# A fused Mamba-2 layer and feed-forward product: another order of projection tiles, of loads at the batch change and of the last step's work

## What was changed

The order of the projection tiles becomes gates first, with two x tiles in slot 6. The SiLU of x, B and C is done in two parts (low x with B and C in slot 6, high x in slot 7), and that of the raw gates in slot 6. GpSimd's order in a slot becomes mask, decayed x, skip. At the batch change the input comes back in four pairs of pieces, each with a semaphore of its own, and the weight loads of the next slot are issued after the first pair. In the last step output weight rows 2 to 7 have buffers of their own (in the other `xs`) and are loaded together; the sign matrix goes to `wraw` in slot `LAST`, its low part is made by GpSimd; the tokens are only centred ahead of the product (by ScalarE for the first six blocks), and the reciprocal root is multiplied in with the scale behind it. Block 6 is turned between the halves of an output product, and the last block's product, addition and store are done in two halves.

```diff
-SLOT_TILES = ("xg", "xg", "xx", "xx", "xx", "BCg", "ggg", "gg")
+SLOT_TILES = ("gg", "gg", "xx", "xx", "xx", "BCg", "xxg", "gg")
...
+CONVS = [t for t in TILES if t != "g"]
+CONV_TILE = [{"x": CONVS[:n].count("x"), "B": XT, "C": XT + 1}[t] for n, t in enumerate(CONVS)]
+LAST_LOW_X, LAST_BC = CONV_TILE.index(HT - 1), CONV_TILE.index(XT + 1)
 RAW_GATES = TILES[:FIRST_TILE[X_SILU_SLOT]].count("g")
...
-        sign_raw, fn = gate[LAST_FREE][:, 0:KT], gate[LAST_FREE][:, KT:KT + 2]
+        sign_last, fn = gate[LAST_FREE][:, 0], gate[LAST_FREE][:, KT:KT + 2]
+        sign_raw = [wraw[:, kt] for kt in range(RING)] + [sign_last]
...
+        def o_raw(s, c):
+            return xs[LAST_FREE][:, c - 2] if s == STEPS - 1 and c >= 2 else oraw[:, c % 2]
         def fn_tokens(f):
...
         LAST = NSLOT - SLOTS
         FFN_NORM = [LAST + 1 + f for f in range(B * U - 2)] + [NSLOT, NSLOT + 1]
-        FFN_TURN = [q + 1 for q in FFN_NORM]
-        FFN_MUL = [min(q + 2, NSLOT + 2) for q in FFN_NORM]
         END = NSLOT + 2
-        def feed_forward(sl, norm, turn, mul):
+        LATE = B * U - 2
+        FFN_TURN = [q + 1 for q in FFN_NORM[:LATE]] + [NSLOT, END]
+        FFN_MUL = [q + 2 for q in FFN_NORM[:LATE]] + [NSLOT + 1, END]
+        FFN_ADD = FFN_MUL[:LATE] + [END, END]
...
                 if sl.q0 == (G - 1) * SLOTS:
                     sp.wait_ge(proj_mm, PT * G)
-                    sp.dma_start(flat(hThi[:, :, :]).bitcast(F32), hT_d[0]).then_inc(hT_ld, 16)
-                    sp.dma_start(flat(hTlo[:, :, :]).bitcast(F32), hT_d[1]).then_inc(hT_ld, 16)
-                load_w(sl.at(1))
+                    for kt in range(KT):
+                        if kt == 1:
+                            load_w(sl.at(1))
+                        cols = slice(kt * T, (kt + 1) * T)
+                        sp.dma_start(hThi[:, kt].bitcast(F32), hT_d[0][:, cols]).then_inc(hT_ld[kt], 16)
+                        sp.dma_start(hTlo[:, kt].bitcast(F32), hT_d[1][:, cols]).then_inc(hT_ld[kt], 16)
+                if sl.q0 != (G - 1) * SLOTS:
+                    load_w(sl.at(1))
...
                 to = sl.at(1) if k == SLOTS - 1 else sl
-                if to.cur and to.q0 >= SLOTS and k in (SLOTS - 1, 0, 1):
+                if sl.q0 == LAST:
+                    sp.wait_ge(y_lo, START + LAST)
+                    sp.wait_ge(y_sq, START + LAST)
+                    for c in range(2, XT):
+                        sp.dma_start(o_raw(STEPS - 1, c), ow_d[(G - 1) * XT + c]).then_inc(o_last_ld[c - 2], 16)
+                if to.cur and to.q0 >= SLOTS and k in (SLOTS - 1, 0, 1) and sl.q0 < LAST:
                     for c in {SLOTS - 1: range(0, 2), 0: range(2, 6), 1: range(6, XT)}[k]:
                         sp.wait_ge(o_lo, to.s * XT + c - 1)
                         sp.dma_start(oraw[:, c % 2], ow_d[group(to, 0) * XT + c]).then_inc(o_ld[c % 2], 16)
+                if sl.q0 == LAST:
+                    sp.wait_ge(w_lo, PT * STEPS)
+                    sp.dma_start(wraw[:, 0:RING], sign_d[0:RING * P].rearrange("(k p) o -> p k o", p=P)).then_inc(sign_ld, 16)
                 if sl.q0 == LAST + 1:
                     sp.wait_ge(y_gated, START + LAST)
-                    sp.dma_start(sign_raw, sign_d.rearrange("(k p) o -> p k o", p=P)).then_inc(sign_ld, 16)
+                    sp.dma_start(sign_last, sign_d[RING * P:KT * P]).then_inc(last_ld, 16)
             walk(slot)
-            for n in range(B * U):
+            for n in range(B * U - 1):
                 sp.wait_ge(ffn_up, n + 1)
                 sp.dma_start(out_d[n // U, (n % U) * P:(n % U + 1) * P, :], acc[:, n // U, n % U]).then_inc(out_st, 16)
-            sp.wait_ge(out_st, 16 * B * U)
+            for half in range(2):
+                cols = slice(half * H // 2, (half + 1) * H // 2)
+                sp.wait_ge(ffn_up, B * U + half)
+                sp.dma_start(out_d[B - 1, (U - 1) * P:T, cols], acc[:, B - 1, U - 1, cols]).then_inc(out_st, 16)
+            sp.wait_ge(out_st, 16 * (B * U + 1))
...
+            def input_loaded(kt):
+                pe.wait_ge(hT_ld[kt], 32)
...
-                           input_ready if sl.q0 == -SLOTS and j == 0 else None).then_inc(proj_mm, 1)
...
                 pe.wait_ge(o_lo, sl.s * XT + (hf + 1) * HT)
                 pe.wait_ge(y_lo, START + sl.n() + 1)
                 if hf == 0:
                     pe.wait_ge(acc_up, START + u_done)
+                def half_done(j):
+                    if j == HT // 2:
+                        between(sl)
                 last = split3(out_ps[:], lambda j: yhi[:, j], lambda j: ylo[:, j], lambda j: ohi[:, hf * HT + j],
-                              lambda j: olo[:, hf * HT + j], HT, hf == 0, hf == 1)
+                              lambda j: olo[:, hf * HT + j], HT, hf == 0, hf == 1, half_done if between else None)
                 last.then_inc(out_mm, 1)
...
-                pe.wait_ge(x_silu, 3 * sl.s + 3)
+                pe.wait_ge(x_silu, 3 * sl.s + (2 if sl.k == 0 else 3))
...
+            def multiply_last(f):
+                tok = fn_tokens(f)
+                for half in range(2):
+                    cols = slice(half * H // 2, (half + 1) * H // 2)
+                    out = (y_ps, st_ps)[half][:, cols]
+                    rows = [(sign_part(whi, hThi, kt)[:, half] if kt == RING else whi[:, kt, cols],
+                             sign_part(wlo, hTlo, kt)[:, half] if kt == RING else wlo[:, kt, cols]) for kt in range(KT)]
+                    pe.wait_ge(ffn_hi, f + 1)
+                    for kt in range(KT):
+                        for i in range(2):
+                            pe.matmul(out, hThi[:, kt, tok], rows[kt][i], start=kt == 0 and i == 0, stop=False)
+                    pe.wait_ge(ffn_lo, f + 1)
+                    for kt in range(KT):
+                        last = pe.matmul(out, hTlo[:, kt, tok], rows[kt][0], start=False, stop=kt == KT - 1)
+                    last.then_inc(ffn_mm, 1)
...
-                    for stage in (out_project, sum_squares) if sl.k == 2 or sl.q0 >= LAST else (sum_squares, out_project):
-                        if stage is out_project or sl.k % 2 == 0:
-                            stage(sl.at(-1))
+                    if sl.q0 == NSLOT:
+                        def between(done):
+                            sum_squares(done)
+                            turn(LATE)
+                        out_project(sl.at(-1), between)
+                    else:
+                        for stage in (out_project, sum_squares) if input_late or sl.k == 2 or sl.q0 >= LAST else (sum_squares, out_project):
+                            if stage is out_project or sl.k % 2 == 0:
+                                stage(sl.at(-1))
                 if input_late:
                     project(sl, sl.tiles())
...
-            feed_forward(Slot(END), None, turn, multiply)
+            turn(B * U - 1)
+            multiply_last(B * U - 1)
...
             def leave_projection(sl, j):
                 p, c = 1 - sl.par, KIND_INDEX[j]
+                if IS_CONV[j]:
...
                 act.wait_ge(proj_mm, PT * (sl.s + 1) + j + 1)
                 if sl.q0 == 0:
-                    act.wait_ge(dt_tr, B)
...
-            def silu_x(sl):
+            def silu_low_x(sl):
                 p = 1 - sl.par
-                for h in range(2):
-                    act.wait_ge(taps, last_tap(sl.s + 1, (h + 1) * HT - 1))
-                    v = xs[p][:, h * HT:(h + 1) * HT]
-                    act.activation(v, v, ACT.Silu).then_inc(x_silu, 1)
+                act.wait_ge(taps, last_tap(sl.s + 1, LAST_LOW_X))
+                v = xs[p][:, 0:HT]
+                act.activation(v, v, ACT.Silu).then_inc(x_silu, 1)
+                act.wait_ge(taps, last_tap(sl.s + 1, LAST_BC))
+                act.activation(bc[p][:], bc[p][:], ACT.Silu).then_inc(x_silu, 1)
+            def silu_high_x(sl):
+                v = xs[1 - sl.par][:, HT:XT]
                 act.wait_ge(taps, last_tap(sl.s + 1, CONV - 1))
-                act.activation(bc[p][:], bc[p][:], ACT.Silu).then_inc(x_silu, 1)
+                act.activation(v, v, ACT.Silu).then_inc(x_silu, 1)
             def silu_gate(sl):
...
-                    act.wait_ge(o_ld[c % 2], 16 * (sl.s * (XT // 2) + c // 2 + 1))
+                    if sl.s == STEPS - 1 and c >= 2:
+                        act.wait_ge(o_last_ld[c - 2], 16)
+                    else:
...
                                    scale=par[sl.par][:, PAR_N + c:PAR_N + c + 1]).then_inc(o_hi, 1)
-            def split_sign():
-                act.wait_ge(sign_ld, 16)
+            def split_sign(kts):
                 act.wait_ge(proj_mm, PT * STEPS)
-                for kt in range(KT):
-                    act.activation(sign_part(whi, hThi, kt), sign_rows(sign_raw, kt), ACT.Copy).then_inc(sign_hi_up, 1)
+                for kt in kts:
+                    if kt < RING:
+                        act.wait_ge(sign_ld, 16)
+                    else:
```

(155 more changed lines are left out.)

29 lines of the change are left out of this document (13 added, 16 removed).

## The computation

```python
x = hidden_states                                   # [2, 512, 512] fp32
proj = layernorm(x) @ in_proj_w.T                   # gate 8192, xBC 8192 + 2*8*128, dt 128
gate, xBC, dt = split(proj)
xBC = silu(depthwise_causal_conv(xBC, taps=4) + conv_b)
x_, Bm, Cm = split(xBC)                             # 128 heads x 64; 8 groups of B, C of 128
dt = clip(softplus(dt + dt_bias), 0.001, 100); A = -arange(1, 129)
# per head, chunks of 128 tokens, cs = cumsum(dt * A) inside the chunk
Y = (C B^T * exp(cs_l - cs_s) * causal) @ (x_ * dt) + C @ carried_state * exp(cs) + x_ * D
yg = Y * silu(gate)
out = yg * rsqrt(mean(yg^2 over the group of 1024) + 1e-5) * norm_w
x = x + out @ out_proj_w.T
x = x + (layernorm(x) @ sign) * softplus(scale)     # sign [512, 512]
```

## Baseline

| what | value |
|---|---|
| time, median of 3 (lowest to highest) | 1662.12 us (1659.9 to 1662.4) |
| profiled execution, its own time | 1659.8 us |
| its span in the profile | 1658.0 us |
| PE busy (matmul) | 1612.6 us, 97% |
| DVE busy | 1369.8 us, 83% |
| ACT busy | 1167.9 us, 70% |
| POOL busy | 1043.2 us, 63% |
| granted PE clock, mean | 0.994 |

### Its profile

The page is one execution under the profiler, slowest core; times in us unless marked ns, Lnnn a source line. Parts: engine busy times, 40 slices in busy tenths (PEclk is TensorE's granted clock), DMA queues, the critical chain, the costliest instruction groups (busy, mean ns, idle before and its releaser), DMA issues.

```text
span 1658.0 us, 28685 instructions
## 1 busy us (share of the span) xinstructions
PE 1612.6 (97%) x9812; PEld 1285.8 (78%) x9812; DVE 1369.8 (83%) x1973; ACT 1167.9 (70%) x2339; POOL 1043.2 (63%) x1039
## 2 busy tenths in 40 slices
PE   6989999999999999998999999999999999999888
PEld 5767778787787878776787777878777787877676
DVE  6779696988969698894978969697896969889696
ACT  4676868678686876867677686867868687786752
POOL 2366676766767676674767667576676767667452
PEclk9999999999999999999999999999999999999999
DMA  3742332433333343333434333343333324333221
GB/s 120 210 137 90 113 124 94 137 110 119 115 110 112 108 127 106 133 115 124 134 105 129 101 118 121 100 138 105 115 115 111 124 96 134 111 122 109 77 102 38
DMA packets 104718, 191.08 MB, mean 115 GB/s; under 512 B 28544, under 2 KB 31744, under 8 KB 104064
## 3 DMA queue, kind: packets, MB, share of 16 engines
q1 hardware_dynamic: 104576, 189.26, 35.6%
HBM read 183.45 MB, written 5.77 MB: 114 GB/s over the span
## 4 chain that ended last, share of the span: by engine, by line
PE 92%; DVE 2%; ACT 2%; issue 1%; POOL 1%; DMA 1%; SPq 0%; DVEq 0%; ACTq 0%; POOLq 0%
PE proj_ps L409 47%; PE out_ps L409 21%; PE y_ps L532 8%; PE st_ps L545 6%; PE y_ps L537 5%; PE xT_ps L508 3%; PE xT_ps L495 1%; PE misc_ps L515 1%; DMA oraw<-in_ow 1%; POOL wlo L781 0%; PE misc_ps L514 0%; DVE olo L1052 0%; SPq L324 0%; ACT seg L701 0%; ACT ohi L714 0%
## 5 line engine op out<-in xcount | busy, mean ns | idle before, releaser
L781 POOL TENSOR_TENSOR wlo<-wraw,whi 128x512 fp32r<-128x512 f32 x288 | 368.3, 1297 | 195.1 <-ACT whi L624 195.0
L409 PE MATMUL proj_ps<-hThi,whi 128*128 128x512 f32 x1152 | 465.9, 404 | 8.5 <-POOL wlo L781 5.3
L409 PE MATMUL proj_ps<-hThi,wlo 128*128 128x512 f32 x1152 | 452.3, 393 | 0.0
L409 PE MATMUL proj_ps<-hTlo,whi 128*128 128x512 f32 x1152 | 451.0, 391 | 0.0
L701 ACT ACTIVATE seg<-seg,dtcs 128x128 f32<-128x128 f32 x1024 | 312.7, 388 | 95.7 <-POOL seg L813 95.7
L841 POOL TENSOR_TENSOR sq<-ysq 128x256 f32<-128x256 f32 x128 | 117.6, 919 | 324.5 <-ACT ysq L682 324.5
L1006 DVE SCALAR_TENSOR_TENSOR xs<-proj_ps,par,xs 128x511 f32<-128x511 f32 (+2 forms) x384 | 286.0, 745 | 24.2 <-ACT xs L651 15.2
L409 PEld LDWEIGHTS proj_ps<-hThi,whi 128*128 128x128 f32 x1152 | 218.0, 189 | 52.1 <-POOL wlo L781 6.4
L409 PEld LDWEIGHTS proj_ps<-hThi,wlo 128*128 128x128 f32 x1152 | 217.6, 189 | 48.1
L409 PEld LDWEIGHTS proj_ps<-hTlo,whi 128*128 128x128 f32 x1152 | 218.1, 189 | 42.5 <-issue 0.7
L409 PE MATMUL out_ps<-ohi,yhi 128*128 128x512 f32 x512 | 232.9, 455 | 0.0
(11 more groups left out here) (149 smaller groups left out, 2815.0 us busy)
## 6 DMA issues: line engine op xcount, KB each, us to landing
wraw<-in_w SPq DMA_DIRECT2D x288, 256.0 KB, 3.0
csb<-cs_scratch SPq DMA_DIRECT2D x128, 512.0 KB, 4.2
oraw<-in_ow SPq DMA_DIRECT2D x128, 256.0 KB, 2.7
out<-acc SPq DMA_DIRECT2D x8, 256.0 KB, 2.0
acc<-in_x SPq DMA_DIRECT2D x4, 256.0 KB, 3.8
acc<-in_x SPq DMA_DIRECT2D x1, 1024.0 KB, 7.4
hT_scratch<-ohi SPq DMA_DIRECT2D x1, 1024.0 KB, 5.0
hT_scratch<-olo SPq DMA_DIRECT2D x1, 1024.0 KB, 7.2
```

What stands on the lines that cost most here:

```text
L409: last = pe.matmul(out, a(kt), m(kt), start=start and kt == 0 and i == 0, stop=stop and kt == n_k - 1 and i == 2)
L781: pool.tensor_tensor(wlo[:, j % RING], wraw[:, j % RING], whi[:, j % RING].bitcast(F32), ALU.subtract).then_inc(w_lo, 1)
```

## Measured

Change in run time: -0.66%.

The changed kernel takes 1650.16 us (median of 4 runs, 1648.57 to 1651.99) against 1661.22 us before (4 runs): ratio 0.9934, 95% interval 0.9917 to 0.9951. The kernel is 11.1 us faster; 17.1 us were forecast. The profiled execution took 1650.86 us, its span is 1649.1 us, 8.9 us less than before.

A forecast was written before the change was run, and what follows sets the result against it. TensorE was taken to bound the kernel, busy 100.00 of 100 us in ordinary steps. Gains of 4.5, 8, 4.5 and 1.5 us sum to 18.5 of 1662.12, or 1643.6; with overlap 1645 us was predicted, range 1637 to 1654.

The forecast's parts named there:

- The close: At the very end: filling the 3.01 us hole by an earlier turn and shortening the last chain brings 4.5 us.
- The root taken off the chain: At the very end: the last chain loses the root and part of a product, within the 4.5 us there.
- The entry of the last step: Start of the last step: output weights loaded at once and less work for VectorE bring 8 us back.
- VectorE's relief: Start of the last step: GpSimd and ScalarE take sign split and centring off VectorE, within the 8 us there.
- The batch change: At the batch change: input back in four pieces, next weights loaded early; 4.5 us of up to 7.4 us goes.
- The steady steps: Ordinary steps: TensorE is full, so reordering gains nothing; evener VectorE load and no new wait expected.
- The feared loss of 1.6 us a step: Each of 15 steps: late skip and slot 6 x add waits, 24 us lost, 1668 us; chance of slower 0.06.
- The opening: First step: decayed x ahead of skip shortens the 4.0 us wait by 1.5 us, less if otherwise bound.

## Afterwards

### Why the time fell, and by less than forecast

**The main cause of the gain is the last step.** With the old last step and all the rest of the change the kernel took 1656.06 us; with the new one it takes 1650.16 us. That is 5.9 of the 11.1 us; by the traces, one execution of each, the last step became 7.8 us shorter than in the kernel before and 8.4 us shorter than in the one with only the last step old. Two parts of it were undone alone. With the old close (the last block but one turned a slot later, the last product whole) the kernel took 1655.54 us, 5.4 us more, and TensorE's idle 3.0 and 1.5 us near the end were back. With the last output weights through two buffers it took 1653.16 us, 3.0 us more, and ScalarE idled 5.23 us for a load. The two sum to 8.4 us, more than the 5.9 us of the whole; each timed difference is uncertain by two to three us, so this is no contradiction.

**The close was sized nearly right.** 4.5 us were forecast from filling a hole of 3.01 us and from shortening the last chain. The traces of before and after show 4.05 us, the run with the old close 5.4. The difference is TensorE's clock: the product behind the hole took 2.97 us in the kernel before, but 4.44 and 4.57 us in two kernels with the old close, so filling the hole saves 1.5 us more in some executions than in others. The root taken off the chain was named as a part of the gain. The kernel with the old close keeps the root off, and from the start of the hole to the last addition it takes 12.45 us, or 10.98 us without the slow clock, as the kernel before does (10.93 us): the root gave nothing that shows.

**The entry of the last step was sized at twice what it is.** 8 us were forecast and 3.75 measured. The forecast took the last output weights loaded at once and VectorE's relief from splitting the sign and centring the tokens together. The step that failed is the relief. The loads gave 4.4 us by the traces. The relief gave nothing without them: with it, but with two buffers, the stretch from the entry to the output product near the end takes 80.99 us; with neither it takes 80.31 us in the kernel before and 79.34 us in the one with all else changed. The loads without the relief were not run, so what the relief adds to them stays open. VectorE was busy for 19.56 of 20 us in the changed kernel's entry, more than before (17.31), and two of its splits of output weights, 0.75 us at best, took 1.37 us each, the first 0.7 us of them beside the sign's low parts that GpSimd had taken over and the rest beside GpSimd's mask and decayed x. TensorE now waits 3.6 us for the sum of y and 2.9 us for the mean square, both from VectorE. With two of the sign parts moved a slot later the wait was still 3.4 us and the time 1651.35 us, no better. The splits read both inputs from SBUF, as does GpSimd's decayed x. The slowing agrees with the Trainium skill, "SBUF — State Buffer", section "Who interferes with whom": a VectorE instruction with two SBUF inputs contends with a GpSimd instruction that reads SBUF.

**The batch change was sized at three to four times what it is.** 4.5 us were forecast from the input coming back in four pieces. Over the two steps around it the lead grew by 1.07 us, 1.4 us with the slower steady steps taken out. The step that failed is the cause: TensorE had not waited for the input before. The input's last part had landed by 774.6 us, and its first product started at 780.4 us. TensorE had idled 1.6 us for the decayed x, 1.7 us for x times dt and 2.4 us for the weights' low part, and this part was not late for its load either: ScalarE made the high part ahead of it only at 786.2 us, behind an evacuation and a set of exponentials. The last two waits are gone. The change also puts that ScalarE split first (it starts at 776.46 us) and moves two VectorE splits behind x times dt; that these two moves are what removed the waits fits the traces, and neither was undone alone. Now TensorE idles 2.2 us for the decayed x and 2.1 us for the mean square, and the clock stays at its lower level for about 4 us, as before (granted 0.91 in 20 us in both kernels). In this slot the projection is late, so TensorE has nothing to fill the chain of small steps with. VectorE's timeline shows the mean square directly behind two output weight splits, for which it had idled 7.8 us; that their place in its queue causes the 2.1 us was read, not tested.

**The steady steps were forecast unchanged, and lose 0.16 us each.** The period is 97.47 instead of 97.30 us, about 2.1 us over the 13 steps outside the ends and the batch change. With the old tile order in the changed kernel it was 97.35 us, so the order causes most of it; what the rest is stays open. The same kernel took 1649.63 us: over the whole kernel the new order makes no difference that can be measured, in either direction. The feared loss of 1.6 us a step did not occur.

**The opening gave more than forecast, and not for the reason given.** 1.5 us were forecast from GpSimd making the decayed x earlier. The first output product starts at 109.50 us before and at 104.47 to 107.41 us in the five kernels that have all of the change up to the last step, 2.1 to 5.0 us sooner, from one execution of each. The 4.0 us wait for the decayed x is gone, but one of 3.7 us for the late SiLU of high x stands in its place. With GpSimd's old order 1.3 us of the wait are back, the product starts at 108.32 us and the kernel takes 1651.55 us, too close to tell from the changed kernel's time. A cause that the forecast did not name shows in the traces: with gates as the first tiles the product for dt of the second batch starts at 38.5 to 40.4 us, with x first at 42.7 us, in the kernel before as in the changed one with the old tile order. From there to the first output product it is 66.8 us before and 65.5 to 67.0 us in the five, so their lead arises ahead of it. It is not the whole account: the changed kernel with the old tile order reaches the first output product at 107.70 us, 1.8 us sooner than before, without that lead. With the old last step the kernel is 4.65 us faster than before, which is this opening and the batch change less the steady steps' loss.

Together: the forecast of 1645 us took 18.5 us of gains, less some overlap; the entry and the batch change were oversized by about 4 and 3 us and the steady steps' loss of 2 us was missing, while the opening was undersized by 0.6 to 3.5 us. The measured 1650.16 us lies inside the range of 1637 to 1654 us, in its upper half.

### What to carry to other kernels

Where one engine is full in steady state, gains lie where its work runs out; before sizing one, list every wait that ends there and ask which comes next, as a removed wait of 4.0 us can leave one of 3.7 us in its place. Work moved from VectorE to GpSimd was no relief here, where VectorE stayed busy for 19.56 of 20 us: look at what VectorE's own instructions take while the other runs. A load chain through two buffers is worth breaking where buffers fall free at the end of a kernel; here it gave 4.4 us, and the entry of the last step gained 3.75 us. An order of work that makes no difference in steady state can still move the opening: ask what the very first tiles wait for.

### What the runs showed of the hardware

A VectorE instruction on 128x8 elements (the end decay, both inputs in SBUF) took 0.15 us with GpSimd idle. Beside a GpSimd instruction on 128x512 it took 1.00 us in one kernel and 1.22 us in another, and in both it ended within 0.02 us of that instruction's end (1578.26 against 1578.24 us, 1575.70 against 1575.68 us).

TensorE's clock fell at the batch change after a wait of 2.2 us. Its timeline in the changed kernel shows the spacing at either level:

```profile
776.04 0.63 PE L455 MATMUL out_ps<-ohi,yhi 128*128 128x512 f32 x1
776.47 0.63 PE L455 MATMUL out_ps<-olo,yhi 128*128 128x512 f32 x1
...
778.45 0.39 PE L455 MATMUL out_ps<-ohi,yhi 128*128 128x512 f32 x1
778.68 0.39 PE L455 MATMUL out_ps<-olo,yhi 128*128 128x512 f32 x1
```

Starts are 0.43 us apart at 1.2 GHz and 0.23 us at 2.4 GHz. The Trainium skill, "TensorE: Matmul & The Clock Gate", section "Wait — 56ns, not 53.3ns?", gives 426.7 and 215.7 ns for this size: the trace agrees at the lower level and shows some 0.01 us more at the upper one.

The same idle time does not always cost the clock: behind the hole of 3.01 us the product of twelve matmuls took 2.97 us in the kernel before, 4.57 us in the one with only the last step old and 4.44 us in the one with only the close old, with the same order of TensorE's work right before it. The openings of five kernels, alike in their code, differ by 2.9 us (104.47 to 107.41 us), so a lead at the opening read from one execution is uncertain by that much.
